# An expert tile may hold fewer than 128 new rows, the first pair of tiles runs at step three (counted from zero), and one-hots are made among the raw statistics

### Which function is being tuned?

```python
# x: (3125, 256), 50000 edges sorted by dst, E = 8 experts, H = 1024, top 2
x = x + _L0_gnn_ref(_layernorm(x), src, dst, edge_weight, w_nbr, w_own, bias)
x = x + _L0_ffn_ref(_layernorm(x)[None], Wr, br, ln_g, ln_b, W1, b1, W2, b2)[0]

# _L0_gnn_ref
h = x @ w_nbr
msgs = adj_vals[:, None] * h[edge_src]
agg = jax.ops.segment_sum(msgs, edge_dst, num_segments=x.shape[0])
return agg + x @ w_own + bias

# _L0_ffn_ref
probs = softmax(xt @ Wr + br)
top_p, top_idx = jax.lax.top_k(probs, 2)
weights = top_p / top_p.sum(axis=-1, keepdims=True)
xe = layernorm(xt) * ln_g[e] + ln_b[e]
h = gelu(xe @ W1[e] + b1[e])
y = h @ W2[e] + b2[e]
out = (weights * y of the two chosen experts).sum
```

### Which lines change?

`next_tile` caps the rows that a tile counts at 128 and lets it count fewer (`fresh`). The tile still loads 128 rows, those that end at its last new row, so that older rows of the bucket (or the 128 zero rows that now stand in front of each bucket) fill it up. `rows_back` multiplies the rows that aren't new by zero. LEAD goes from 6 to 3, so 42 tiles run in the loop instead of 36, and MT, the most tiles there can be, goes from 56 to 63. The W2 loads go out three in a step. The order inside a step changes on TensorE, VectorE and ScalarE. The one-hots of the first three groups are made among the raw statistics. All five stages of tab have a buffer of their own. The nested tests of the last tiles become flat ones.

```diff
     NQ = SLOTS // Q
-    LEAD = 6
+    LEAD = 3
     EARLY = 2 * (NT + 1 - LEAD)
     FIRST = EARLY - 4
     SURE = -(-2 * N // P)
-    MT = (2 * N + E * (P - 1)) // P
+    LEFT = E * (P - 1)
+    MT = EARLY + (LEFT + 2 * P + LEFT) // P
     TRASH = NROW
     PAD_AT = E * BUCKET
     NW, NX, NY = 3, 4, 4
-    assert NG == 2 * NT - 1 and KD == 2 and NT == TG * NTG and WX == AT_B2 + D
-    assert FRONT + N <= NROW and NROW + P <= BUCKET and EARLY <= SURE
+    assert NG == 2 * NT - 1 and KD == 2 and NT == TG * NTG and WX == AT_B2 + D and NTG * TG * D <= NW * WX
+    assert FRONT + N <= NROW and NROW + P <= BUCKET and EARLY <= SURE and MT > SURE
 
     def enough(a):
 
-        return min((a + LEAD + 2) // 2, NT - 1)
+        return min(a // 2 + LEAD - 2, NT - 1)
 
     ctx = ExitStack()
...
-                sp.dma_start(xn_v[g], xg_stage[g % NXG].rearrange("p (t d) -> p t d", t=TG)
-                             ).then_inc(xn_out[g % NXG], 16)
-            for k in range(NXG):
-                sp.wait_ge(xn_out[k], 16 * len(range(k, NTG, NXG)))
+                sp.dma_start(xn_v[g], xg_stage[g].rearrange("p (t d) -> p t d", t=TG)).then_inc(xn_out, 16)
+            sp.wait_ge(xn_out, 16 * NTG)
 
             def store(t):
...
+            sp.wait_ge(pads_ready, 1)
             sp.dma_start(out[TRASH:TRASH + P, :], pad[:, 0:D]).then_inc(trash_out, 16)
+            for e in range(E):
+                sp.dma_start(buckets[e * BUCKET:e * BUCKET + P, :], pad[:, :]).then_inc(pads_out, 16)
 
             for i in range(NT - 1):
                 if i >= 1:
                     store(i - 1)
-                for e in range(2 * i - 1, min(2 * i + 1, E)):
-                    if e >= 1:
-                        out_weights(e)
+                for e in range(3 * i + 1, min(3 * i + 4, E)):
+                    out_weights(e)
                 a, b = tiles_of(i + 1)
                 if a is not None:
...
 
             store(NT - 2)
+            tokens(FIRST + 2)
+            weights(FIRST + 2)
             store(NT - 1)
-            weights(FIRST + 2)
+            tokens(FIRST + 3)
...
-            tokens(FIRST + 2)
-            tokens(FIRST + 3)
             for a in range(FIRST + 4, SURE):
+                tokens(a)
                 weights(a)
-                tokens(a)
             for a in range(SURE, MT):
                 sp.wait_ge(tile_ready, a + 1)
                 with sp.If(sp.value_load(tile_used[0:1, a:a + 1], min_val=0, max_val=1)):
+                    tokens(a)
                     weights(a)
-                    tokens(a)
-            sp.wait_ge(pads_out, 16 * E)
             sp.wait_ge(x1_out, 16 * NT)
             sp.wait_ge(trash_out, 16)
...
             iota(rel_base[:, :], [[-(P // 2), NG], [0, CG]], FRONT, 0)
             iota(iota_e[:, :], [[0, 2], [1, E]], 0, 0)
-            iota(bucket_at[:, :], [[BUCKET, E]], 0, 0)
+            iota(bucket_at[:, :], [[BUCKET, E]], P, 0)
             iota(node_id[:, :], [[P, NT]], 0, 1)
...
-                    last = dve.tensor_scalar(xg_stage[g % NXG][:, t * D:(t + 1) * D], xs[:, c * D:(c + 1) * D],
+                    last = dve.tensor_scalar(xg_stage[g][:, t * D:(t + 1) * D], xs[:, c * D:(c + 1) * D],
                                              mv[:, 2 * c:2 * c + 1], rstd[:, c:c + 1], ALU.subtract, ALU.mult)
                 last.then_inc(xn_by_dve, 1)
...
 
+            def one_hot(g, k):
+                c = g * CG + k
+                if g >= NG:
+                    return
+                s = c % SLOTS
+                if k == 0 and g >= RING:
+                    dve.wait_ge(group_done, g - RING + 1)
+                last = dve.tensor_scalar(S[:, s * P:(s + 1) * P], iota_f[:, :], rel[:, c:c + 1], wgt_sb[:, c:c + 1],
+                                         ALU.is_equal, ALU.mult)
+                if k == CG - 1:
+                    last.then_inc(s_ready, 1)
+
+            dve.wait_ge(wgt_in, 16)
             for g in range(RING):
                 if g:
                     dve.wait_ge(raw_stat, g)
                 raw_stats(g)
-                if g:
-                    raw_scales(g - 1)
-            raw_scales(RING - 1)
-
+                for k in range(CG):
+                    if k == 2:
+                        raw_scales(g)
+                    one_hot(g, k)
             dve.wait_ge(small_in, 5 * 16)
-            dve.wait_ge(wgt_in, 16)
 
             bad = dve.value_load(bad_i[0:1, 0:1], min_val=0, max_val=1)
             with dve.If(bad):
                 acc = y[:, 0:D]
+                dve.wait_ge(s_ready, RING)
                 dve.memset(acc, 0.0).then_inc(r_clear, 1)
...
                 n = step(dve.tensor_tensor(place[:, :], ps_r[:, 0:E], bucket_at[:, :], ALU.add))
-                dve.tensor_tensor(waiting[0:1, :], ps_r[0:1, E:2 * E], bucket_key[0:1, :], ALU.add).then_inc(rank_taken, 1)
+                dve.tensor_tensor(waiting[:, :], ps_r[:, E:2 * E], bucket_key[:, :], ALU.add).then_inc(rank_taken, 1)
                 after(n)
                 n = step(dve.tensor_tensor(placed[:, :].rearrange("p (k e) -> p k e", k=2), m_v,
...
 
             def next_tile(a):
 
-                n = step(dve.tensor_tensor(key[0:1, :], waiting[0:1, :], next_row[0:1, :], ALU.subtract))
-                after(n)
-                n = step(dve.tensor_reduce(most[0:1, :], key[0:1, :], AX.X, ALU.max))
-                after(n)
-                n = step(dve.tensor_scalar(hot[0:1, :], key[0:1, :], most[0:1, :], None, ALU.is_equal))
+                n = step(dve.tensor_tensor(key[:, :], waiting[:, :], next_row[:, :], ALU.subtract))
+                after(n)
+                n = step(dve.tensor_reduce(most[:, :], key[:, :], AX.X, ALU.max))
+                after(n)
+                m = step(dve.tensor_scalar(fresh_i[:, :], most[:, :], float(P), None, ALU.min))
+                n = step(dve.tensor_scalar(hot[:, :], key[:, :], most[:, :], None, ALU.is_equal))
                 if a >= SURE:
                     dve.tensor_scalar(tile_used[0:1, a:a + 1], most[0:1, :], 1.0, None, ALU.is_ge)
-                after(n)
-                n = step(dve.tensor_tensor(at_e[0:1, :], hot[0:1, :], next_row[0:1, :], ALU.mult))
-                after(n)
-                m = step(dve.tensor_reduce(at_f[0:1, :], at_e[0:1, :], AX.X, ALU.add))
-                n = step(dve.scalar_tensor_tensor(out=next_row[0:1, :], in0=hot[0:1, :], scalar=float(P),
-                                                  in1=next_row[0:1, :], op0=ALU.mult, op1=ALU.add))
                 after(m)
-                m = step(dve.tensor_copy(tile_row[0:1, a:a + 1], at_f[0:1, :]))
+                m = step(dve.tensor_copy(fresh[:, :], fresh_i[:, :]))
+                after(n)
+                n = step(dve.tensor_tensor(at_e[:, :], hot[:, :], next_row[:, :], ALU.mult))
                 after(m)
+                m = step(dve.scalar_tensor_tensor(out=next_row[:, :], in0=hot[:, :], scalar=fresh[:, :],
+                                                  in1=next_row[:, :], op0=ALU.mult, op1=ALU.add))
+                after(n)
+                n = step(dve.tensor_reduce(at_f[:, :], at_e[:, :], AX.X, ALU.add))
+                dve.tensor_scalar(is_new[:, a:a + 1], pid[:, :], fresh[:, :], float(P), ALU.add, ALU.is_ge)
+                after(n)
+                n = step(dve.tensor_scalar(tile_row[0:1, a:a + 1], at_f[0:1, :], fresh[0:1, :], float(-P),
+                                           ALU.add, ALU.add))
+                after(n)
                 dve.tensor_scalar(tile_e[0:1, a:a + 1], tile_row[0:1, a:a + 1], 12, None, ALU.arith_shift_right
                                   ).then_inc(tile_ready, 1)
-                after(n)
+                after(m)
 
             def rows_back(a):
...
-
-            for g in range(2):
-                for k in range(CG):
-                    one_hot(g, k)
+                dve.tensor_scalar(at, at, back[:, D + 1:D + 2], is_new[:, a:a + 1], ALU.mult, ALU.mult).then_inc(m_y, 1)
+
...
                 a = tiles_of(i)[0]
                 if i >= 1:
                     zn_scale_of(i - 1, 2 * i + 2)
+                add_group(2 * i)
+                if i >= 1:
+                    route(i - 1, 2 * i + 3)
                 else:
                     for k in range(CG):
-                        one_hot(2, k)
-                add_group(2 * i)
+                        one_hot(3, k)
                 if a:
                     rows_back(a - 1)
                 if i >= 1:
-                    route(i - 1, 2 * i + 3)
                     places(i - 1)
                     na, nb = tiles_of(i + 1)
                     if na is not None:
                         next_tile(na)
                         next_tile(nb)
-                else:
-                    for k in range(CG):
-                        one_hot(3, k)
                 add_group(2 * i + 1)
-                n = with_bias(i)
                 if a is not None:
                     rows_back(a)
-                x1_and_z(i, n)
```

(142 more changed lines are left out.)

1 line of the change is left out of this document (removed).

### Where does the old version spend its time?

How to read it: one execution, slowest core, us unless ns; L and a number is a source line. 1 busy time by engine, 2 the same in 40 slices (tenths; PEclk the granted TensorE clock), 3 DMA queues, 4 the chain that set the end, 5 groups by cost and what they waited for, 6 DMA issues and landing times. The chain is left out here.

```text
span 823.4 us, 15248 instructions
## 1 busy us (share of the span) xinstructions
PE 675.9 (82%) x4670; PEld 636.2 (77%) x4670; DVE 440.4 (53%) x2294; ACT 239.2 (29%) x726; POOL 519.0 (63%) x529
## 2 busy tenths in 40 slices
PE   0056647678998999989999999989998987999982
PEld 0046646668998998889888998889888976999971
DVE  7556655656565655655666556674667365441100
ACT  4451111112332333223332233222322233434330
POOL 7526777777677777777777777777777724222220
PEclk9998877889999999999999999999999998999995
DMA  9805665377557665775577556774677446666630
GB/s 298 293 23 189 213 215 160 110 237 239 162 161 229 225 194 141 227 237 164 167 227 238 188 153 219 237 220 138 205 235 229 131 136 199 213 193 193 200 87 7
DMA packets 57011, 155.08 MB, mean 188 GB/s; under 512 B 10784, under 2 KB 34848, under 8 KB 49248
## 3 DMA queue, kind: packets, MB, share of 16 engines
q1 hardware_dynamic: 27840, 88.16, 31.0%
q0 software_dynamic: 29088, 65.89, 28.9%
HBM read 132.85 MB, written 21.16 MB: 187 GB/s over the span
## 5 line engine op out<-in xcount | busy, mean ns | idle before, releaser
L306 POOL DMA_INDIRECT G<-tab,idx x368 | 354.1, 962 | 132.9 <-issue 111.2
L949 PE MATMUL ps_agg<-S,G 128*128 128x128 f32 x1568 | 214.2, 299 | 86.7 <-DMA G<-tab,idx 43.8
L949 PEld LDWEIGHTS ps_agg<-S,G 128*128 128x128 f32 x1568 | 204.2, 212 | 91.4 <-DMA G<-tab,idx 48.0
L870 ACT ACTIVATE hid_t<-ps_h,wx 128x128 f32<-128x128 f32 x416 | 118.9, 368 | 319.9 <-PE ps_h L1022 319.9
L1038 PE MATMUL ps_o<-w_sb,hid_t 128*128 x832 | 195.3, 389 | 5.0 <-issue 5.0
L1022 PE MATMUL ps_h<-xe_t,wx 128*128 128x128 f32 x1664 | 195.8, 276 | 0.9 <-issue 0.9
L1022 PEld LDWEIGHTS ps_h<-xe_t,wx 128*128 128x128 f32 x1664 | 192.4, 192 | 2.8 <-issue 1.2
L1038 PEld LDWEIGHTS ps_o<-w_sb,hid_t 128*128 128x128 f32 x832 | 159.0, 196 | 27.1 <-issue 6.6
L363 POOL DMA_INDIRECT out<-y,y_idx x52 | 83.8, 1612 | 101.5 <-DMA out<-y,y_idx 44.4
L553 DVE TENSOR_SCALAR S<-iota_f,rel,wgt_sb 128x128 f32<-128x128 f32 x392 | 129.0, 363 | 1.4 <-issue 1.4
L720 DVE TENSOR_TENSOR y<-ps_o,wx 128x256 f32<-128x256 f32 x52 | 22.1, 425 | 176.0 <-PE ps_o L1038 147.4
(11 more groups left out here) (119 smaller groups left out, 551.6 us busy)
## 6 DMA issues: line engine op xcount, KB each, us to landing
wx<-W1x SPq DMA_DIRECT2D x52, 1158.0 KB
w_sb<-W SPq DMA_DIRECT2D x8, 1024.0 KB, 6.9
xe<-buckets SPq DMA_DIRECT2D x52, 129.0 KB, 4.9
G<-tab,idx POOLq DMA_INDIRECT x368
xs<-x SPq DMA_DIRECT2D x5, 640.0 KB, 9.1
tab<-wx SPq DMA_DIRECT2D x5, 640.0 KB, 7.7
out<-xs SPq DMA_DIRECT2D x25, 128.0 KB
buckets<-pad POOLq DMA_DIRECT2D x8, 129.0 KB, 2.5
```

The source lines that it names most:

```text
L306: pool.indirect_dma_start(out=to, out_offset=None, in_=rows, in_offset=bass.IndirectOffsetOnAxis(ap=at, axis=0)).then_inc(done, 16)
L870: act.activation(hid_t[:, (k * KH + j) * P:(k * KH + j + 1) * P], ps_h[:, j // 4, j % 4 * P:(j % 4 + 1) * P], ACT.Gelu, bias=wx[:, w * WX ...
L949: last = pe.matmul(ps_agg[:, g % 2, d * P:(d + 1) * P], G[:, s * D + d * P:s * D + (d + 1) * P], S[:, s * P:(s + 1) * P], start=(k == 0 an ...
```

### What were the times without the change?

| | before |
|---|---|
| time, median of 3 | 820.72 us (819.41 to 825.72) |
| profiled execution, time / span | 825.27 / 823.4 us |
| TensorE matmul busy | 675.9 us (82%) |
| GpSimd busy | 519.0 us (63%) |
| VectorE busy | 440.4 us (53%) |
| ScalarE busy | 239.2 us (29%) |
| HBM traffic | 154 MB, 187 GB/s over the span |
| granted TensorE clock, mean | 0.941 |
| expert tiles run | 52 |
| start of the last scatter-add | 810.47 us |

### What did the forecast say?

GpSimd's instruction stream was taken to set the pace until the last gather, TensorE afterwards. The terms summed as 820.7 - 43 + 12 + 13 - 11 + 5 - 1 = 796 us, range 779 to 815 us.

### Did it help?

Run time went down by 4.1%.

| | before | after |
|---|---|---|
| time, median | 821.62 us (819.41 to 825.72) | 788.93 us (786.05 to 790.81) |
| span of the profiled execution | 823.4 us | 786.5 us |
| TensorE matmul busy | 675.9 us (82%) | 678.9 us (86%) |
| expert tiles run | 52 | 55 |
| last node tile's x1 (its rows after the GNN) ready | 670.9 us | 667.7 us |

The ratio is 0.959, with a 95% interval of 0.954 to 0.964: 32.7 us faster. The time was forecast at 796 us.

The account below looks back on a forecast made before the run.

Parts of the forecast that it names:

- What bounds the kernel: GpSimd's instruction stream sets the pace until the last gather, filling the time to about 654 us; TensorE sets it afterwards.
- Six tiles moved into the loop: Six tiles go from the tail into steps three to five: tail -43 us, six more scatter-adds on GpSimd +12 us.
- two more tiles: Early tiles find 150 to 300 rows missing over the first pairs, so 1.5 to 2 tiles more: +13 us.
- One-hots among the statistics: At the start, earlier one-hots let the first gather behind them start near 45 us, not 56.1: -11 us on GpSimd's path.
- Guarded tiles, early weights and a low clock: More guarded tiles at the end, W2 fetched in three steps beside gathers, early pairs at low granted clock: +5 us.
- The order of logits and ranks: The new order of logits and ranks saves perhaps 1 us at the last steps.
- The slower end: Partial tiles add five, not two (+22 us), and early weight traffic delays gathers (+20 us): about 838 us.

### Why was the prediction right, and where its terms were off?

The kernel got 32.7 us faster (821.62 to 788.93 us), where 24.7 us were forecast. The main cause is not the rule in the change's name. With all the reordering, the early one-hots and the flat tests undone, the rule of partial tiles and the earlier first pair (with the zero rows, the W2 loads and the buffers of tab as in the changed kernel) gave 11.7 of 36.6 us on one chip (814.41 against 826.15 us; the whole change 789.58). The other two thirds came from four smaller parts, which, undone one at a time, cost 24 us together, or 27 us by the kernel before on their chip. The largest single one is the new order inside the loop steps: with it alone undone the kernel took 801.15 us, 11.6 us more. With the old order behind the loop it took 5.0 us more. So the order of work inside the steps and behind the loop, worth 16.6 us, is the main cause of the measured gain, ahead of the rule itself.

- **What bounds the kernel: right.** GpSimd issues a DMA every 1.26 us and more in the loop, and TensorE runs a tile every 7.24 us in the tail, before and after. But the forecast summed up GpSimd's DMAs to about 654 us and took the stream as full. It had 10.5 us of waits for the places of node tiles (the bucket rows to which the scatter writes) behind the first one, 8.4 us of them beyond the usual gap. A stream that nearly sums up to the span still has room.
- **Six tiles moved into the loop, -43 us of tail and +12 us of loop; two more tiles, +13 us: the sum was off by little.** Back at the old step for the first pair, everything else new, the kernel ran 52 tiles instead of 55, its loop was 9.7 us shorter and its end 19.5 us longer, 8.6 us slower in all. The size that failed is that of the extra tiles: three, 21.7 us, and not 13. So half of the tail that was moved came back, and the net was 9 to 12 us where the terms made it 18.
- **One-hots among the statistics, first gather near 45 us, -11 us, all on GpSimd's path: this step failed.** The gathers started earlier still, the first at 37.3 us instead of 56.1, but the ninth only 10.8 us earlier. And the first bucket scatter sits in the same stream and waits for the places of node tile 0, which came only 5.5 us earlier (70.0 against 75.5 us). With the one-hots behind the statistics again the kernel took 793.45 us, 3.9 us more.
- **Guarded tiles, early weights and a low clock, +5 us: partly wrong.** With four more unused tiles to test, the time behind the last matmul grew by 3.4 us. Of the first pair's layers the low clock caught one, the first layer of the first tile: it took 6.16 us instead of 3.73, and TensorE doesn't set the pace there. From 120 to 200 us TensorE was busy 79 us in place of 62 and the granted clock rose from 0.84 to 1.00; with the first pair at its old step again the same stretch had 58 us and 0.81. The W2 loads were never undone alone, so their price stays open. And the forecast didn't price the flat form of the tests. With the nested form back the kernel took 792.92 us, 3.3 us more, as TensorE stood for 3.16 us ahead of the last tile's second layer and ran that layer in 5.40 us instead of 3.62. That is under half of the 7.5 us by which the last tile got shorter; why the kernel before had two such holes and this form one is open.
- **The order of logits and ranks, -1 us: the term that was mis-sized most.** It was looked for at the last steps alone. There the old order cost 5.0 us (794.58 us): TensorE waited 1.49 us for the bucket rows of a tail tile, which land late, and ran the layers around it slowly (5.45 and 5.40 us instead of 3.73 and 3.62). Inside the steps it cost 11.6 us: ranks (the matmuls behind which the places are worked out) queued on TensorE behind a first layer and two transposes give the places late, GpSimd then waits in the middle of its gathers (12.4 us in 11 waits), and what an engine that sets the pace loses there is lost for good.
- The slower end (838 us) rested on five more tiles and on weight traffic that delays gathers. Three came, and the gathers' waits in the loop grew by nothing that a row shows (104.8 us before and 104.2 after between 76 and 640 us, all in gaps of 0.3 us).

The terms that were too good (extra tiles 9 us, one-hots 7 us) and those that were too small (order 16 us, tests 3 us) partly cancelled. That the time came out 7 us from the forecast and inside its range is in good part luck: more than half of the gain came from an order that was priced at 1 us and from tests that were not priced at all.

### What carries over to other kernels?

List, for the engine that sets the pace, each wait inside its stream that is longer than its usual gap. A reordering on another engine is worth about the sum of the waits that it ends (12.4 us of waits, 11.6 us of time here), and an earlier start is worth only what is left at the next wait in the same stream. When work is moved forward by letting it be done in part, count the units that come back: here six tiles moved and three returned. A change with a name and some "tidying" in it should be taken apart by undoing one piece at a time; the tidying was two thirds of this gain.

### What did the runs show of the hardware?

- A hole on TensorE in which it waited for nothing that the trace shows (releaser "issue", 2.85 and 1.71 us in the kernel before, 3.16 us and 3.52 us in the two altered forms with nested tests) stood in every kernel with nested tests, where the first unused tile's test fails, in the kernel before once more two matmuls behind. The traces of the kernels with flat tests, six of them, have none of a microsecond or more, with as many tests or more.
- A short stop can cost more than itself, but need not. Right behind stops of 3.16 us (nested tests) and of 4.10 us (rows that came late), 16 matmuls that else take 3.62 us took 5.40 and 5.63 us, at a granted clock of 0.68 and 0.64; behind a stop of 3.52 us they took 3.71 us at 1.00. The same stop of 1.29 us at the same place behind the loop was followed by 5.40 us in one execution of the changed kernel and by 3.71 us in another. So 1.8 to 2.0 us come and go between executions, and what decides it no run here shows.
